# A decoder layer on eight cores: second attention with two heads a slot in 64-row tiles, and value products of four heads in float32 column strips

### What is the reference?

```python
q = _heads(x @ Wq + bq); k = _heads(x @ Wk + bk); v = _heads(x @ Wv + bv)
att = jnp.einsum('bhqd,bhkd->bhqk', q, k) * scale
att = jnp.where(causal[None, None], att, -jnp.inf)
y = jnp.einsum('bhqk,bhkd->bhqd', jax.nn.softmax(att, axis=-1), v)
qc = _heads(x @ Wcq + bcq); kc = _heads(cross_input @ Wck + bck); vc = _heads(cross_input @ Wcv + bcv)
attc = jnp.einsum('bhqd,bhkd->bhqk', qc, kc) * scale
y = y + jnp.einsum('bhqk,bhkd->bhqd', jax.nn.softmax(attc, axis=-1), vc)
y = y.transpose(0, 2, 1, 3).reshape(x.shape[0], T, C)
return y @ Wp + bp
```

### What was edited?

- A slot now holds two heads, one in partitions 0 to 49 and one in 64 to 113; scores and most side products contract over 64-row tiles. The loop has 80 steps, each for a pair of heads: one key tile of both (cross) or two pieces of both (near).
- Probabilities and values stay float32; the splits on GpSimd and VectorE, the three-part values and their preparation go. Each head has a 32-column strip of the output (16 value columns, 16 of ones); value products of four steps come together. In the middle two quads of heads the four strips take turns; in the cross steps of the first and last quad only one pair, two strips, does.
- Groups of maxima are 10 (cross and near apart) where there were 8 (both together). The first group is the cross maxima of one pair. A group's maxima go into the slots with six DMAs where there were three, again five steps ahead.
- Joins are one product in place of two. The slots' rows of -1 come from a GpSimd memset, no longer from 8 DMAs.

```diff
-        self.pieces = ([(u, 0, NQ, 0), (u + 2, LATE, MASKED, NQ)] if near
-                       else [(2 * u, 0, NQ, 0), (2 * u + 1, 0, NQ, NQ)])
+        self.pieces = [(u, 0, NQ, 0), (u + 2, LATE, MASKED, NQ)] if near else [(u, 0, NQ, 0)]
...
-        v16 = sb("v16", [P, H, TT, V2], BF16, vroom)
-        vc16 = sb("vc16", [P, H, CTX // P, V2], BF16, vroom)
+        v16 = sb("v16", [P, H, TT, V2], F32, vroom)
+        vc16 = sb("vc16", [P, H, CTX // P, V2], F32, vroom)
...
+            def head_rows(near, p, ab, n):
+                return slots_of(near)[64 * ab:64 * ab + n, p % RING2, :]
...
             def own_score(s):
...
                 bank = score_bank(s)
-                for x, (j, q0, w, c) in enumerate(s.pieces):
-                    dst = bank[:, 0, c:c + w] if s.near else bank[:, x, 0:w]
-                    mm = eng.matmul(dst, keys(s.slot, j * P, P), slots[:, s.slot, q0:q0 + w],
-                                    start=True, stop=True)
...
+                heads = [head_rows(s.near, s.pair, ab, ROWS2) for ab in range(BOTH)]
+                for j, q0, w, c in s.pieces:
+                    for ab in range(BOTH):
+                        mm = eng.matmul(bank[:, ab, c:c + w], heads[ab][:, keys(j)], heads[ab][:, q0:q0 + w],
+                                        start=(c == 0), stop=True, skip_group_check=True)
+                if s.near:
+                    for ab in range(BOTH):
+                        for j, q0, w, c in s.pieces:
+                            mm = eng.matmul(bank[:, ab, c:c + MASKED], identb[:, :], own_mask[:, j, :], start=False,
+                                            stop=True, skip_group_check=True)
...
-            def own_weigh(s):
...
-                    eng.matmul(dst, v[:, s.h, j, :], hi[:, c:c + w], start=first, stop=False, skip_group_check=True)
-                    mm = eng.matmul(dst, v[:, s.h, j, :], probs_lo[:, ring, c:c + w], start=False, stop=last,
-                                    skip_group_check=True)
+            def own_weigh(k):
+
+                steps = STEPS[UNIT_STEPS * k:UNIT_STEPS * (k + 1)]
+                eng.wait_ge(own_exped, steps[-1].t + 1)
...
+                order = [(s, x, ab) for s in steps for x in range(len(s.pieces)) for ab in range(BOTH)]
+                if steps[0].quad not in SINGLE_QUADS or steps[0].near:
+                    order.sort(key=lambda one: (one[0].u, one[1]))
+                for s, x, ab in order:
+                    j, q0, w, c = s.pieces[x]
+                    strip = 2 * (s.pair % 2) + ab
+                    v = (v16 if s.near else vc16)[:, BOTH * s.pair + ab, j, :]
...
+                    mm = eng.matmul(ps_o[V2 * strip:V2 * strip + V2, s.set % 2, q0:q0 + w], v,
+                                    probs[:, s.t % PRING, ab, c:c + w], start=first, stop=last, skip_group_check=True)
                 mm.then_inc(own_summed, 1)
...
             for tick in range(TICKS):
                 if tick < len(STEPS):
                     own_score(STEPS[tick])
                 sides(tick)
-                if 0 <= tick - LAG < len(STEPS):
-                    own_weigh(STEPS[tick - LAG])
+                k, late = divmod(tick - LAG + 1, UNIT_STEPS)
+                if late == 0 and k > 0:
+                    own_weigh(k - 1)
```

More of the change, by code:

```diff
@@ L68 @@
 ROWS2 = STACK + 2
[L69 to L76, removed]
+V2 = 2 * DH2
+BOTH = 2
+PAIRS = H // BOTH
+QUAD = 4
+QUADS = H // QUAD
+RING2 = 4
+PRING = 10
+LAG = 2
+UNIT_STEPS = 4
 GROUPS = H // GRP
@@ L96, with __init__ @@
 class Step:
[L99 to L105, removed]
-        self.pieces = ([(u, 0, NQ, 0), (u + 2, LATE, MASKED, NQ)] if near
-                       else [(2 * u, 0, NQ, 0), (2 * u + 1, 0, NQ, NQ)])
+    def __init__(self, t, near, pair, u):
+        self.t, self.near, self.pair, self.u = t, near, pair, u
+        self.quad = pair // 2
+        self.slot = pair % RING2
+        self.set = 2 * self.quad + int(near)
+        self.pieces = [(u, 0, NQ, 0), (u + 2, LATE, MASKED, NQ)] if near else [(u, 0, NQ, 0)]
@@ L109, in __init__ @@
         self.width = sum(w for _, _, w, _ in self.pieces)
+CROSS_UNITS, NEAR_UNITS = CTX // P, 2
+SINGLE_QUADS = (0, QUADS - 1)
 def second_steps():
     steps = []
[L115 to L119, removed]
+    for q in range(QUADS):
+        pairs = (2 * q, 2 * q + 1)
+        if q in SINGLE_QUADS:
+            order = [(False, p, u) for p in pairs for u in range(CROSS_UNITS)]
+        else:
+            order = [(False, p, u) for u in range(CROSS_UNITS) for p in pairs]
+        order += [(True, p, u) for u in range(NEAR_UNITS) for p in pairs]
+        for near, p, u in order:
+            steps.append(Step(len(steps), near, p, u))
@@ L120, in second_steps @@
     return steps
 STEPS = second_steps()
-FIRST = {}
-for _s in STEPS:
[L126 to L152, removed]
@@ L155 @@
-SHARES = split_shares()
-def shares_until(who, t):
-    return sum(1 for step in SHARES[:t + 1] for w, _, _ in step if w == who)
+GROUPS2 = []
+for _q in range(QUADS):
+    _pairs = (2 * _q, 2 * _q + 1)
+    GROUPS2 += [(False, (p,)) for p in _pairs] if _q in SINGLE_QUADS else [(False, _pairs)]
+    GROUPS2.append((True, _pairs))
+FIRST = [min(s.t for s in STEPS if s.near == near and s.pair in pairs) for near, pairs in GROUPS2]
+GROUP_OF = {(near, p): g for g, (near, pairs) in enumerate(GROUPS2) for p in pairs}
@@ L163 @@
+LAST_OF, LAST_IN_SET, FIRST_IN_SET = {}, {}, {}
+for _s in STEPS:
+    LAST_OF[_s.near, _s.pair] = _s.t
+    LAST_IN_SET[_s.set] = _s.t
+    FIRST_IN_SET.setdefault(_s.set, _s.t)
+TICKS = len(STEPS) + LAG
+SLOT_ORDER = [(near, p) for near, pairs in GROUPS2 for p in pairs]
 TURN_AHEAD = 5
@@ L167, with group_units @@
 LATE_UNITS = [("own", 0), ("own", 1)]
-JOINED = 2
-PIECES = 1
 FINISH = {}
+def group_units(g):
+    near, pairs = GROUPS2[g]
+    if near:
+        return ([("near_b", g, p, ab) for p in pairs for ab in range(BOTH)] + [("near_a", g, ab) for ab in range(BOTH)]
+                + [("halo", g, 0), ("turn", g)])
+    return ([("cross", g, p, ab, tile, half) for p in pairs for tile in range(2) for half in range(2) for ab in range(BOTH)]
+            + [("halo", g, half) for half in range(2)] + [("turn", g)])
 def side_schedule():
@@ L180, in put @@
         at.setdefault(t, []).append(unit)
[L182 to L202, removed]
@@ L204, in side_schedule @@
-    quiet = FIRST[GROUPS2 - 1] - TURN_AHEAD + 1
-    for n, unit in enumerate(LATE_UNITS):
[L206 to L222, removed]
+    units = [(unit, FIRST[g] - TURN_AHEAD) for g in range(len(GROUPS2)) for unit in group_units(g)]
@@ new lines, in side_schedule @@
+    early = len(group_units(0)) + EARLY2
+    for unit, _ in units[:early]:
+        put(-1, unit)
+    units = units[early:]
+    done, owed = 0, 0.0
+    for t in range(len(STEPS)):
+        last = {deadline: n + 1 for n, (_, deadline) in enumerate(units)}
+        owed += max([(n - done) / (deadline - t + 1) for deadline, n in last.items() if n > done], default=0.0)
+        while owed > 0.5 and done < len(units):
+            put(t, units[done][0])
+            done, owed = done + 1, owed - 1
@@ L223, in side_schedule @@
+    assert done == len(units)
+    quiet = FIRST[-1] - TURN_AHEAD + 1
+    for n, unit in enumerate(LATE_UNITS):
+        put(quiet + n, unit)
+    for quad in range(QUADS):
+        for near in (False, True):
+            c, half = divmod(quad, 2)
+            t = LAST_IN_SET[2 * quad + int(near)] + LAG + 3
+            put(t, ("join", near, c, half))
+            if half == 1:
+                FINISH.setdefault(min(t + 2, TICKS - 1) if c == 0 else TICKS + int(near), []).append((near, c))
     order = [unit for t in sorted(at) for unit in at[t]]
@@ L294, in decoder_layer @@
         own = sb("own", [P, TT, NQ], F32)
-        join = sb("join", [P, 4, P], F32)
+        join = sb("join", [P, 2, P], F32)
         halo_valid = sb("halo_valid", [P, 1], F32)
@@ L646, in stacks_written, with load_head @@
                     eng.wait_ge(st_out[s], 48 * len([m for m in range(stages) if m % STAGES == s]))
[L648 to L653, removed]
+            def load_head(near, p):
+                s, width = p % RING2, NQ + (S if near else CTX)
+                for ab in range(BOTH):
+                    eng.dma_start(slots_of(near)[64 * ab:64 * ab + STACK, s, 0:width].bitcast(F32),
+                                  (near_stack if near else cross_stack)[BOTH * p + ab]).then_inc(head_loaded[near][s], 16)
             def own_max(g):
                 eng.wait_ge(own_max_kept, g + 1)
-                s = ENTRIES * (g % 2)
-                to = slots[STACK:ROWS2, s:s + ENTRIES, :].bitcast(F32)
+                slots, (pairs, places) = slots_of(GROUPS2[g][0]), max_rows_of(g)
                 frm = mx_rows[:, g % 2, :].bitcast(F32)
[L661 to L665, removed]
+                np, first = pairs.stop - pairs.start, places.start
+                for ab in range(BOTH):
```

(182 more changed lines are left out.)

215 lines of the change are left out of this document (72 added, 143 removed).

### Where does the old version spend its time?

The page is one execution under the profiler, slowest core; times in us unless marked ns, Lnnn a source line. Parts: engine busy times, 40 slices in busy tenths (PEclk is TensorE's granted clock), DMA queues, the critical chain, the costliest instruction groups (busy, mean ns, idle before and its releaser), DMA issues.

```text
span 421.5 us, 8328 instructions; the slowest of 8 cores (410.9 to 421.5 us)
## 1 busy us (share of the span) xinstructions
PE 354.9 (84%) x2513; PEld 234.8 (56%) x2513; DVE 243.7 (58%) x500; ACT 155.1 (37%) x298; POOL 139.7 (33%) x179
## 2 busy tenths in 40 slices
PE   2979788999999969985598999999999999886061
PEld 1423346677877848763365666675666577652021
DVE  0257986665666512253558767666566667366964
ACT  2423324333333421353114343444444346515811
POOL 2338103223333384013006454464544555100020
PEclk9978999999999999888869999999999999999567
DMA  7973945555776541335554211111111200000000
GB/s 199 288 174 40 214 87 108 121 112 121 163 151 141 149 154 39 118 110 140 151 90 135 56 35 44 49 46 46 39 39 40 54 1 2 2 1 2 1 1 25
DMA packets 23338, 36.74 MB, mean 87 GB/s; under 512 B 5888, under 2 KB 13952, under 8 KB 23296
## 3 DMA queue, kind: packets, MB, share of 16 engines
q1 hardware_dynamic: 23024, 35.95, 35.4%
q10 hardware_dynamic: 272, 0.26, 0.2%
HBM read 16.84 MB, written 6.58 MB: 56 GB/s over the span
## 4 chain that ended last, share of the span: by engine, by line
PE 61%; DMA 13%; DVE 7%; issue 5%; SPq 5%; DVEq 4%; ACT 3%; ACTq 0%
PE ps L1044 10%; PE ps_o L1067 7%; DMA w2n<-in_L_ffn_w 5%; PE ps_o L1068 4%; PE ps_o L776 4%; PE ps_s L1005 3%; PE ps L904 3%; PE ps L718 3%; PE ps_s L1025 3%; PE ps_s L750 2%; DMA qk<-qk 2%; DMA wxp<-in_L_xattn_Wp 2%; DVEq L1477 2%; PE ps_o L821 2%; PE ps_s L985 2%
## 5 line engine op out<-in xcount | busy, mean ns | idle before, releaser
L1819 POOL TENSOR_TENSOR probs_lo<-probs 128x520 f16<-128x520 f32 (+2 forms) x74 | 66.8, 905 | 70.6 <-ACT probs L1306 70.5
L1306 ACT ACTIVATE probs<-ps 128x520 f32<-128x520 f32 (+1 forms) x96 | 54.5, 568 | 79.0 <-PE ps L1044 45.2
L1775 POOL TENSOR_TENSOR pl_wide<-p_wide 128x512 f16<-128x512 f32 (+1 forms) x32 | 25.9, 827 | 79.6 <-ACT p_wide L1210 79.6
L1573 DVE TENSOR_REDUCE mx_half<-ps_s 128x1 f32<-128x512 f32 x60 | 40.2, 688 | 18.6 <-PE ps_s L1005 17.0
L1044 PE MATMUL ps<-slots 128*128 128x260 f32 x192 | 50.5, 337 | 0.0
L1210 ACT ACTIVATE p_wide<-ps_s 128x512 f32<-128x512 f32 (+1 forms) x48 | 25.3, 527 | 50.4 <-PE ps_s L752 49.6
L1044 PEld LDWEIGHTS ps<-slots 128*128 128x128 f32 x192 | 31.6, 190 | 15.7 <-issue 13.0
L1380 DVE TENSOR_REDUCE mx<-ps 128x1 f32<-128x512 f32 (+1 forms) x64 | 28.1, 483 | 13.9 <-PE ps L720 13.9
L1005 PE MATMUL ps_s<-slots 128*128 128x512 f32 x60 | 27.6, 482 | 8.6 <-DMA slots<-cross_stack 4.5
L1067 PE MATMUL ps_o<-probs,vc 128*64 128x260 bf16 x128 | 33.7, 289 | 0.0
L1068 PE MATMUL ps_o<-probs_lo,vc 128*64 128x260 f16 x128 | 31.8, 272 | 0.0
(11 more groups left out here) (251 smaller groups left out, 731.1 us busy)
## 6 DMA issues: line engine op xcount, KB each, us to landing
qk<-qk SPq DMA_DIRECT2D x48, 256.0 KB, 3.5
slots<-cross_stack SPq DMA_DIRECT2D x16, 240.8 KB, 3.4
cross_stack<-stage SPq DMA_DIRECT2D x12, 256.0 KB
slots<-near_stack SPq DMA_DIRECT2D x16, 144.8 KB, 2.5
near_stack<-stage SPq DMA_DIRECT2D x6, 256.0 KB
wv<-in_L_attn_Wv SPq DMA_DIRECT2D x1, 1024.0 KB, 7.8
w1n<-in_L_ffn_w SPq DMA_DIRECT2D x1, 1024.0 KB, 14.8
wq<-in_L_attn_Wq SPq DMA_DIRECT2D x1, 1024.0 KB, 15.1
```

The source lines that it names most:

```text
L1306: eng.activation(dst, src, ACT.Exp, scale=SCALE2).then_inc(own_exped, 1)
L1573: op = eng.tensor_reduce(mx_half[:, tile, i, half:half + 1], bank, AX.X, ALU.max)
L1775: eng.tensor_tensor(pl_wide[:, s, 0:w], p_wide[:, s, 0:w], upper(p_wide[:, s, 0:w]), ALU.subtract)\
L1819: eng.tensor_tensor(probs_lo[:, t % PRING, c0:c1], probs[:, t % PRING, c0:c1], upper(probs[:, t % PRING, c0:c1]), ALU.subtract).then_inc(c ...
```

### How long did it take before?

| what | value |
|---|---|
| median of 3 runs | 430.51 us (lowest 430.4, highest 450.09) |
| span of the profiled execution, slowest core | 421.5 us (cores: 410.9 to 421.5); a device time of that execution by itself is not on record |
| PE busy, whole span | 354.9 us (84%) |
| DVE, ACT, POOL busy | 243.7, 155.1, 139.7 us |
| first score of the step loop, last value product of it | 223.80 us, about 368.3 us |
| PE share of the chain that ended last | 61% |

### What did the forecast say?

TensorE was taken to bound the step loop; 430.5 - 9 (value products) - 17 (scores) - 8 (gaps at shape changes) - 4 (earlier start) + 7 (maxima stalls) gave about 399 us, 8 times in 10 between 384 and 419.

### What happened to the run time?

Slower: a run takes 8.8% more time than it did.

The changed kernel took 468.97 us (median of 4 runs, 467.22 to 471.92) against 430.89 us of the kernel before: a ratio of 1.0883, 95% interval 1.0838 to 1.0928. Timed again where the kernel before took 420.87 us it took 462.06 us, 1.0968 (1.089 to 1.1046). All runs behind this one are from a chip on which the kernel before took 420.9 to 421.6 us; it is called the second chip (that the first timing was on another one is inferred from its times). Some executions are slow ones, in which the cores of one die are granted less clock; ratios and intervals leave them out, medians do not.

What follows compares the result with a forecast made beforehand.

Steps and rivals of the forecast that it cites:

- Value products in four strips: Step loop: float32 value products side by side in column strips take an estimated 30 us against 39; 9 us saved.
- The danger named: Value products: float32 strips don't run side by side, 80 us not 30, time about 448; slower by over 2% given 0.09.
- Scores of two heads side by side: Step loop's scores: two heads in separate row halves and banks run together; 15 to 18 us saved, 17 in the sum.
- Fewer changes of shape: Step loop: gaps between full-width and value products come once in four steps, less what masks and halos add; 8 us saved.
- The maxima: Groups' maxima: six DMAs in a row with five shorter steps of lead stall about 1 us a group; 7 us lost.
- The earlier start: Before the loop: the first group no longer waits for near heads; 4 us saved.

### Why was the prediction wrong?

The forecast was 399 us, with 0.85 for faster by over 2%; the kernel became 8.8% slower (468.97 us against 430.89; on the second chip 462.06 against 420.87).

**The step that failed, and the main cause: the sum had no term for TensorE's clock, and the loop ran mostly at half clock.** The forecast read every duration (value products, scores, gaps between them) in the loop before, at full clock, and so took that clock to stay. It did not. With queries and keys in 64-row tiles the loop's granted clock was 0.64 on both chips, where it had been 1.00, and the loop took 180 us where it had taken 144. With the same instructions and nearly the same waits, but scores and side products over all 128 rows, the clock was 0.88, the loop 146 us and the time 425.8 us, against 462.1 us for the change itself on the second chip. With the side products alone over all rows the clock was 0.79 and the time 445.5 us, although the tile shape then changed more often (175 times against 153); so changes of shape are not the main cause, and the kernel before has 183 of them, between strips and full width, at full clock. Idle time alone is not it either: the fast loop with full rows stands idle for 26.8 us and the changed one for 26.1, and the records show 12 us without a gap at 1.2 GHz.

The Trainium skill's page "TensorE: Matmul & The Clock Gate", Part 1, says that the throttled state is the default and that activity releases it. The kernel with two added full-array products a step agrees in direction: its clock was 0.88 against 0.64 without them, and it took 455.7 us against 462.1. But the profile's busy time was no measure of that activity here, since 4.00 us busy of 4.00 went with a clock of 0.50.

**The work itself: near the forecast, with luck in it.** In the 180.08 us of the changed kernel's loop TensorE is busy for 154.50 at a mean clock of 0.64, about 99 us at full clock, and idle for 25.6. That makes some 124 us at full clock if the waits stay as they are, and 115 if they shrink with the clock (180 x 0.64); both are estimates. The forecast's own terms for value products, scores, gaps and stalls give 117 (144 - 9 - 17 - 8 + 7); the 110 in its text leaves the stalls out. Put in place of the 180 us, 115 to 124 make 404 to 413 us of the 469 of the first timing, where 399 was forecast. But two misses partly cancel in it: busy time went from 141 to 99 us, 42 saved where value products, scores and gaps were to give 34, and idle time from 3.6 to 25.6 us, 22 more where 7 had been set aside. Summed from each product's start to the next one's, times the clock, value products with their gaps went from 50 us to 28, scores from 35 to 23, and side products, halos, turns and joins, of which the sum counts only gaps, from 52 to 39 (estimates; medians of the cores). No kernel was run with the narrow tiles, full clock and no added work.

**Value products in four strips: right.** The forecast was about 0.5 us for as many products as run side by side, 30 us in all. At full clock eight products in two strips took 1.95 us, eight in four strips 1.09 us, and 16 near products 1.53 us; with 64 cross products of the one kind, 64 of the other and four groups of near ones that is 15.6 + 8.7 + 6.1, about 30 us. The danger named, that float32 strips would not run side by side and the time be 448 us, did not come about; the time was above it for another reason.

**Scores of two heads side by side: right in kind, too large.** They do run together, but a pair costs 0.22 us against 0.35 us one after the other. For 64 cross pairs that is 8 us at full clock, and by the sum over the loop all scores together saved some 12 (35 to 23 us); 15 to 18 us had been counted, near pairs included.

**Fewer changes of shape: hardly, though the gain came.** Eight us were forecast from fewer gaps around the value products. Bursts of value products are fewer, but masks, halos, turns and joins are full height between 64-row products, and core 0's loop has 153 changes where it had 183, 114 of the 153 in height alone. One of height costs about 0.1 us even at full clock: two heads' scores hold TensorE for 0.32 us ahead of a full-height product and for 0.22 us ahead of a 64-row one. The gain shows all the same in the sums over the loop: value products with their gaps saved 22 us (50 to 28), where 9 and 8 had been counted.

**The maxima: the stall was there, elsewhere.** Seven us were set aside for six DMAs in place of three in each group. TensorE waited for such DMAs only once, ahead of the first score. Inside the loop it waited 11.3 us in nine waits for VectorE, because a group's turn now comes right behind its last halo product, and 9.1 us more for side banks.

**The earlier start: not so.** Four us were to be saved because the first group needs no near heads any more. The first score began at 218.4 us (median of cores, second chip) against 218.9 before. On the slowest core the first turn came 15.3 us ahead of the first score, where it had been 5.1 us, and TensorE waited 10.3 us for the first group's maxima. The queue issues in program order: ahead of those six DMAs it has twelve head loads at 0.42 us each, near heads among them, which begin only once the near heads' stores have landed, and three stores; the last of the six lands 5 us after its issue.

What stays open: how much of the 36 us that full rows gave back is clock and how much the 114 changes of shape that went with it; and by what rule narrow products leave the clock low. With the side products alone over all rows, where changes of height were added, 17 us of it came back. The changed kernel lost 41 us on the second chip and its loop is 36 us longer; the other 5 us were not traced, since the kernel before has no trace from that chip.

### What carries over to other kernels?

A plan that packs narrow products side by side has to be priced at both clocks: if TensorE's granted clock is 1.00 where the old rows were read, ask whether the new stream keeps it, and read the clock row of the profile first when the result disappoints. Products of the same length over the full height of the array raised the clock with no instruction more (here only as a probe, since they mix two heads; rows of zeros were not tried); extra products raised it too, and gave back nearly nothing. When an engine gets less to do, waits that the old order hid, here the turn behind its last halo product, come on to the path.

### What did the runs show of the hardware that was not expected?

- The height of the tiles goes with the granted clock: the same 855 products in the loop at 0.64 with 64-row tiles, 0.70 and 0.79 with one kind of product at full height, and 0.88 with both.
- TensorE was granted 1.2 GHz for 12 us in which the records show it busy without a gap.
- Float32 products in four column strips run side by side at nearly four to one: 0.14 us each (1.09 us for eight) against about 0.5 us for a full-width one (the join before, two in 1.04 us).
- The unchanged first part ran at a clock of 0.80 in the first timing and at 0.99 on the second chip.
- Changes between strips and full width go with a full clock: the kernel before has 183 of them in a loop at 1.00.
